# Expert layers of a decoder: slots of tokens routed in groups of four, with deeper buffers and a slot table spread over partitions

## The diff under test

- The routing steps go over groups of slots: six groups of 4, then 2, 2, 2 and 1 (`GROUPS`), in place of pairs.
- Buffers: 16 places for rows and for outputs, 8 for first weights, 4 for second weights, 3 for turned rows and hidden units.
- PE turns rows two slots ahead, and `product2` comes two slots behind `product1`.
- The router's part of the second weights is copied by POOL (`copy_head`), not by ACT. Registers are loaded for four slots at once. The fourth round's `product2` leaves out the 16 router columns.
- The slot table is computed with one slot per partition (16 numbers a row) and spread to all partitions by a matmul with ones, in place of all 31 slots on every partition (496 numbers a row).

```diff
+GROUPS = [range(s, s + 4) for s in range(0, 24, 4)] + [range(s, min(s + 2, SLOTS)) for s in range(24, SLOTS, 2)]
-    RING = 6
+    RING = 8
+    HOLD = 4
-        self.x = sb("x", [128, R, ROW])
+        self.x = sb("x", [128, 16, ROW])
-        self.y = sb("y", [128, R, NE + ROW])
+        self.y = sb("y", [128, 4 * self.HOLD, NE + ROW])
...
     def tensor(self, pe):
         for r in range(ROUNDS):
+            table(r)
             turn_x(r, 0)
+            turn_x(r, 1)
             for s in range(SLOTS):
                 product1(r, s)
-                if s + 1 < SLOTS:
-                    turn_x(r, s + 1)
-                if s:
-                    product2(r, s - 1)
-                if r + 1 < ROUNDS and s >= 3 and s % 2:
-                    ranks(r, (s - 3) // 2)
+                if s + 2 < SLOTS:
+                    turn_x(r, s + 2)
+                for g, slots in enumerate(GROUPS):
+                    if r + 1 < ROUNDS and s == slots[-1] + 4:
+                        ranks(r, g)
+                if s >= 2:
+                    product2(r, s - 2)
...
     def scalar(self, act):
-            if r + 1 < ROUNDS:
-                nc.scalar.copy(self.w2[:, n % 3, :, 0:NE],
-                               P.w2_route[:, bass.ds(e, 1), :, NE * r:NE * r + NE].rearrange("p o j n -> p (o j) n"))
...
     def gpsimd(self, pool):
+            nc.gpsimd.tensor_copy(self.w2[:, s % 4, :, 0:NE],
+                                  P.w2_route[:, bass.ds(e[s % 4], 1), :, NE * r:NE * r + NE]
+                                  .rearrange("p o j n -> p (o j) n")).then_inc(S["headed"], 1)
...
     def vector(self, dve):
         def slot_table(r):
+            own.mark(V.tensor_scalar(ends, last, lane, None, ALU.is_le))
+            own.after(V.scalar_tensor_tensor(out=o, in0=first, scalar=lane, in1=ends, op0=ALU.is_le,
+                                             op1=ALU.subtract))
+            own.mark(V.tensor_reduce(self.found[:, 0:1], ends, AX.X, ALU.add))
...
+            own.mark(V.tensor_copy(self.table[:, 0], ps[:, RANK, 0:SLOTS]))
+            own.after(V.tensor_scalar(self.table[:, 1], ps[:, RANK, SLOTS:2 * SLOTS], float(SLOT), None, ALU.mult))
             dve.sem_inc(S["tabled"], 1)
...
-            own.mark(V.tensor_tensor(ends, by_slot(last), by_expert(slots), ALU.is_le))
-            own.mark(V.tensor_tensor(starts, by_slot(first), by_expert(slots), ALU.is_le))
-            own.mark(V.tensor_reduce(self.found[:, 0], ends, AX.X, ALU.add))
-            own.after(V.tensor_tensor(o, starts, ends, ALU.subtract))
-            own.after(V.tensor_tensor(b, o, by_slot(v), ALU.mult))
-            own.after(V.tensor_reduce(self.found[:, 1], b, AX.X, ALU.add))
...
         for r in range(ROUNDS):
             slot_table(r)
             copy_x(r, 0)
-            for s in range(SLOTS):
-                if s + 1 < SLOTS:
-                    copy_x(r, s + 1)
-                if s % 2 == 0 and s >= 4:
-                    place(r, s // 2 - 2)
-                if s % 2 == 0 and s >= 2:
-                    choose(r, s // 2 - 1)
+            copy_x(r, 1)
+            for s in range(SLOTS + 5):
+                if s + 2 < SLOTS:
+                    copy_x(r, s + 2)
+                for g, slots in enumerate(GROUPS):
+                    if s == slots[-1] + 4:
+                        place(r, g)
+                for g, slots in enumerate(GROUPS):
+                    if s == slots[-1] + 3:
+                        choose(r, g)
```

More of the change, by code:

```diff
@@ L1713, in __init__ @@
         chunks = len(P.loaded)
-        for k in range(self.RING):
+        for k in range(self.HOLD):
             self.S[f"routed{k}"] = P.routed[k]
             self.base[f"routed{k}"] = 16 * TILES if k < chunks else 0
-            if k < chunks:
-                self.S[f"loaded{k}"], self.base[f"loaded{k}"] = P.loaded[k], 48
         for n in NEW_SIGNALS:
@@ L1721, in __init__ @@
             self.base[n] = 0
+        signals = P.streams[1].signals
+        for name, old in (("spread", "wide"), ("shown", "logits"), ("marked", "gate"), ("headed", "proj")):
+            self.S[name], self.base[name] = signals.sem[old], signals.total[old]
+        for k in range(chunks):
+            self.S[f"loaded{k}"], self.base[f"loaded{k}"] = P.loaded[k], 48
         def sb(name, shape, dt=F32):
@@ L1751, in number, with group, group_of, held @@
         return SLOTS * r + s
-    def pair(self, r, p):
-        return PAIRS * r + p
+    def group(self, r, g):
+        return len(GROUPS) * r + g
+    def group_of(self, s):
+        return next(g for g, slots in enumerate(GROUPS) if s in slots)
     def turn(self, r, s):
         return r * len(range(s % self.RING, SLOTS, self.RING)) + s // self.RING
+    def held(self, r, s):
+        g = self.group_of(s)
+        return 4 * (self.group(r, g) % self.HOLD) + s - GROUPS[g].start
+    def routed_to(self, n):
+        k = n % self.HOLD
+        return self.at(f"routed{k}", 16 * sum(len(GROUPS[i % len(GROUPS)]) for i in range(k, n + 1, self.HOLD)))
+    def held_free(self, eng, n):
+        if n >= self.HOLD:
+            eng.wait_ge(self.S[f"routed{n % self.HOLD}"], self.routed_to(n - self.HOLD))
+        else:
+            eng.wait_ge(self.S[f"routed{n}"], self.at(f"routed{n}", 0))
+    def loads(self, eng, row, first, top):
+        _, values = self.nc.values_load_multi_w_load_instructions(
+            self.table[0:1, row, first:min(first + 4, SLOTS)], engines=[eng], min_val=0, max_val=top,
+            skip_runtime_bounds_check_because="slot_table clamps the experts, and rows of slots that hold any follow from "
+                                              "counts of at most NTOK rows")
+        return values
+    def experts_of(self, eng, first):
+        return self.loads(eng, 0, first, NE - 1)
+    def rows_of(self, eng, first):
+        return self.loads(eng, 1, first, NE * NTOK - SLOT)
     def sync(self, sp):
@@ L1761, in sync @@
         R = self.RING
+        SP = mybir.EngineType.SP
         for r in range(ROUNDS):
             sp.wait_ge(S["tabled"], self.at("tabled", r + 1))
-            for k in range(R if r else len(P.loaded)):
-                sp.wait_ge(S[f"routed{k}"], self.at(f"routed{k}", 16 * self.turn(r, k)))
-            for s in range(SLOTS):
[L1767 to L1776, removed]
-                    if r + 1 < ROUNDS:
[L1778 to L1781, removed]
@@ L1782, in sync @@
-        for k in range(R):
-            sp.wait_ge(S[f"routed{k}"], self.at(f"routed{k}", 16 * self.turn(ROUNDS, k)))
+            for first in range(0, SLOTS, 4):
+                slots = range(first, min(first + 4, SLOTS))
+                e, at = self.experts_of(SP, first), self.rows_of(SP, first)
+                if first == 0:
+                    for n in range(self.group(r, 0), self.group(r, 0) + self.HOLD):
+                        self.held_free(sp, n)
+                for s in slots:
+                    k, n = s % R, self.number(r, s)
+                    if s >= R:
+                        sp.wait_ge(S["hid"], self.at("hid", n - R + 1))
+                    sp.dma_start(self.w1[:, k], self.io["w1"][:, bass.ds(e[s % 4], 1), :]
+                                 .rearrange("p o f -> p (o f)")).then_inc(S[f"loaded{k}"], 16)
+                    if s >= 16:
+                        sp.wait_ge(S["turned"], self.at("turned", n - 15))
+                        sp.wait_ge(S["y_out"], self.at("y_out", n - 15))
+                        if r + 1 < ROUNDS:
+                            sp.wait_ge(S["numbered"], self.at("numbered", self.group(r, self.group_of(s - 16)) + 1))
+                        else:
+                            sp.wait_ge(S["placed"], self.at("placed", self.group(r, 0) + s - 15))
+                    sp.dma_start(self.x[:, s % 16], P.rows[r % 2][bass.ds(at[s % 4], SLOT), :])\
+                        .then_inc(S[f"loaded{k}"], 16)
@@ L1784, in sync @@
+        end = self.group(ROUNDS, 0)
+        for n in range(end, end + self.HOLD):
+            self.held_free(sp, n)
         x = P.by_token[0:NTOK, :].rearrange("(t p) d -> p t d", p=128)
@@ L1816, in product2 @@
                 pe.wait_ge(S["y_out"], self.at("y_out", n - 1))
+            elif s == 0:
+                pe.wait_ge(S["marked"], self.at("marked", r + 1))
             for j in range(HC):
-                mm = nc.tensor.matmul(ps[:, Y + s % 2, 0:NE + D], self.h_t[:, s % 2, 128 * j:128 * j + 128],
-                                      self.w2[:, n % 3, j], start=(j == 0), stop=(j == HC - 1))
+                mm = nc.tensor.matmul(ps[:, Y + s % 2, first:NE + D], self.h_t[:, s % 3, 128 * j:128 * j + 128],
+                                      self.w2[:, s % 4, j, first:], start=(j == 0), stop=(j == HC - 1))
@@ new lines, in table @@
+        def table(r):
+            pe.wait_ge(S["spread"], self.at("spread", 2 * r + 1))
+            nc.tensor.matmul(ps[:, RANK, 0:2 * SLOTS], P.all_bf[:], self.spread[:, 0:2].rearrange("p k s -> p (k s)"),
```

(157 more changed lines are left out.)

145 lines of the change are left out of this document (84 added, 61 removed).

## The program it belongs to

```python
def _unipool_layer(xt, router, W1, W2):          # xt 2048 x 128
    logits = xt @ router                         # 16 experts
    probs = jax.nn.softmax(logits, axis=-1)
    w = jnp.max(probs, axis=-1)
    idx = jnp.argmax(probs, axis=-1)
    def body(acc, params):
        w1, w2, i = params                       # 128 x 512, 512 x 128
        h = jax.nn.silu(xt @ w1) @ w2
        sel = jnp.where(idx == i, w, 0.0)
        return (acc + sel[:, None] * h, None)
    out, _ = jax.lax.scan(body, jnp.zeros_like(xt), (W1, W2, jnp.arange(W1.shape[0])))
    return out
def step(carry, router):                         # once for each of 4 routers
    return (_unipool_layer(carry, router, W1, W2), None)
xt, _ = jax.lax.scan(step, xt, routers)
```

## Baseline

| what | value |
|---|---|
| median of 3 runs | 1642.1 us (1641.08 to 1650.75) |
| the profiled execution's own time | 1651.54 us |
| its span in the trace | 1649.8 us |
| mean granted TensorE clock | 0.783 |
| PE busy | 1212.6 us, 74% |
| DVE busy | 904.1 us, 55% |
| ACT busy | 671.8 us, 41% |
| POOL busy | 212.6 us, 13% |
| first turn of rows in the expert part (line 1799) | 1233.8 us after the span's start |

### Profiler output for the unedited kernel

How to read it: one execution, slowest core, us unless ns; L and a number is a source line. 1 busy time by engine, 2 the same in 40 slices (tenths; PEclk the granted TensorE clock), 3 DMA queues, 4 the chain that set the end, 5 groups by cost and what they waited for, 6 DMA issues and landing times. The chain is left out here.

```text
span 1649.8 us, 27389 instructions
## 1 busy us (share of the span) xinstructions
PE 1212.6 (74%) x9493; PEld 876.9 (53%) x9493; DVE 904.1 (55%) x2730; ACT 671.8 (41%) x1303; POOL 212.6 (13%) x318
## 2 busy tenths in 40 slices
PE   5878688566778888786875567788968757588681
PEld 2545454244545655454542345456767757477581
DVE  5665466754475544554677544755345656656412
ACT  3322254352244443222543522444326646366361
POOL 1000000000000001000000000000012323323332
PEclk7678697775589978775886765799559979899796
DMA  9990000000000000000000000000014435355352
GB/s 353 379 392 11 1 2 1 1 1 1 1 0 1 2 7 8 1 1 1 1 1 0 1 1 1 1 2 1 8 30 134 133 97 144 90 142 131 116 166 77
DMA packets 67400, 100.59 MB, mean 61 GB/s; under 512 B 8699, under 2 KB 30715, under 8 KB 66878
## 3 DMA queue, kind: packets, MB, share of 16 engines
q1 hardware_dynamic: 62782, 89.54, 17.4%
q0 software_dynamic: 4480, 9.30, 1.6%
HBM read 54.38 MB, written 44.41 MB: 60 GB/s over the span
## 5 line engine op out<-in xcount | busy, mean ns | idle before, releaser
L594 DVE TENSOR_REDUCE arena<-ps 128x8 f32<-128x512 f32 x128 | 87.7, 685 | 121.6 <-PE ps L492 120.5
L384 POOL TENSOR_SCALAR var<-moments 128x4 f32<-128x4 f32 x44 | 11.2, 255 | 1085.9 <-DVE moments L372 1085.9
L665 ACT ACTIVATE arena<-arena 128x512 f32<-128x512 f32 x128 | 80.5, 630 | 158.7 <-DVE arena L597 158.3
L1807 PE MATMUL ps<-e_x_t,e_w 128*128 128x128 f32 x992 | 142.7, 289 | 3.1 <-DVE e_x_t L1974 3.1
L1818 PE MATMUL ps<-e_w,e_h_t 128*128 128x144 f32 x992 | 143.6, 289 | 0.0
L1807 PEld LDWEIGHTS ps<-e_x_t,e_w 128*128 128x128 f32 x992 | 127.8, 200 | 6.2 <-DVE e_x_t L1974 5.8
L1818 PEld LDWEIGHTS ps<-e_w,e_h_t 128*128 128x128 f32 x992 | 130.0, 192 | 0.0
L1974 DVE COPY e_x_t<-ps 128x128 f32<-128x128 f32 x124 | 36.0, 290 | 159.1 <-PE ps L1799 158.8
L524 PE MATMUL ps<-v_pairs,arena 128*64 128x18 f32 x2048 | 92.4, 227 | 28.2 <-DVE arena L608 22.9
L508 PE MATMUL ps<-causal,ident_bf 128*128 128x512 bf16 x256 | 92.8, 450 | 24.5 <-ACT arena L671 19.7
L1920 POOL DMA_INDIRECT rows<-e_y,e_place x93 | 89.2, 959 | 155.0 <-DVE e_place L2021 140.2
(11 more groups left out here) (422 smaller groups left out, 2388.3 us busy)
## 6 DMA issues: line engine op xcount, KB each, us to landing
rows<-zero SPq DMA_DIRECT2D x128, 260.0 KB, 7.9
e_w<-in_w SPq DMA_DIRECT2D x124, 256.0 KB, 2.8
e_x<-rows SPq DMA_DIRECT2D x124, 65.0 KB, 2.6
w_exp<-in_w SPq DMA_DIRECT2D x1, 4096.0 KB, 19.7
rows<-e_y,e_place POOLq DMA_INDIRECT x93, 3.0
w_exp<-in_cols SPq DMA_DIRECT2D x1, 1328.0 KB, 13.1
w_exp<-in_cols SPq DMA_DIRECT2D x1, 1152.0 KB, 8.1
xt_all<-in_xt SPq DMA_DIRECT2D x4, 256.0 KB, 11.0
```

The source lines that it names most:

```text
L594: own.after(nc.vector.tensor_reduce(mx[:, n % 2], sc, AX.X, ALU.max))
L665: nc.scalar.activation(prob[:, n % 2], prob[:, n % 2], ACT.Exp, scale=scale).then_inc(S["expd"], 1)
L1807: mm = nc.tensor.matmul(ps[:, H + s % 2, 128 * j:128 * j + 128], self.w1[:, s % R, 128 * j:128 * j + 128], self.x_t[:, s % 2], start=True, ...
```

## Expected

It took PE to bind routed rounds at the last round's rate plus rank matmuls, some 78 us. Savings of 27 us in routed rounds, 8 at round starts and 1 in the last sum to 36: 1642 to 1606 us, range 1588 to 1624.

## Measured

The kernel now needs 4.6% less time.

The kernel after takes 1572.2 us (median of 4 runs, 1569.3 to 1577.1) against 1641.6 us before, a ratio of 0.954 with a 95% interval of 0.950 to 0.958: 69.4 us less, where 36 us had been forecast. The profiled execution of before was some 10 us longer than the median of its runs, so the two traces differ by 79.5 us.

The account below looks back on a forecast made before the run.

Parts of the forecast that it names:

- the last round shows what PE alone allows: Routed rounds: PE binds at the last round's 74.7 us plus rank matmuls, some 78 us, saving 9 us in each of three.
- 3 us for ranks: Routed rounds: the rank matmuls on PE add 3 us a round to the last round's rate.
- perhaps 1 us from batched registers: Last round: loading registers in batches gains perhaps 1 us.
- the pairwise routing on DVE, the ring of six, one slot ahead: Routed slots: DVE's routing round trip, the six places it frees and rows turned one slot ahead hold them at 87.2 us.
- nearly always occupied: Mid routed round: DVE, busy 13.0 of 20 us, is nearly always occupied because each short step waits for the one before.
- The gaps between rounds, 2 us less each: Round starts: DVE's table to ACT's release falls from 5.7 us to 3.5 to 4, saving 8 us over four rounds.
- The feared limits: Expert rounds: POOL's extra copy per slot could become the limit, or PE's clock could fall to half within rounds.
- the slow case: Rounds: longer routing blocks make PE wait in bursts, its clock halves, 3 x 8 us more, 1665 us; chance of slower 0.04.

## Review

### Why the prediction was right in direction and half the size

The main cause of the outcome: the kernel before fed and ordered its slots more slowly than TensorE could work on them, and the change removed both limits, so that in mid round TensorE is busy all 20 of 20 us (15.7 before). The first limit was SyncE, which starts the transfers. It loaded two registers for every slot, each with a check of its bounds, and so could start the loads of one slot only every 2.16 to 2.24 us, where TensorE needs 1.98; the new kernel loads registers for four slots at once, without the check, 1.35 us a slot. With the single loads and their checks alone put back into the new kernel it took 1614.2 us instead of 1572.2. How the two share in this was not measured. The second was a loop between TensorE and VectorE, in which VectorE worked out the places of one pair of slots and chose the experts of the next in one block while TensorE waited to rank that choice, that is, to count the rows of each expert. With registers for four slots and a ring of 8 in the old kernel a routed round (one of the three that route their rows for the next) took 81.0 us, and with the order loosened as well 69.0, against 68.5 in the new kernel and 87.5 in the old.

- **The step that failed: "the last round shows what PE alone allows".** The forecast took the last of the four rounds of before, 74.7 us and without routing, as TensorE's floor, because TensorE looked busy 18.9 of 20 us in it, and added 3 us for ranks: 78 us a routed round. The 3 us for ranks were about right: in the new kernel a routed round is 5.6 us longer than the last (68.5 against 62.9), and 2.5 of these are the last round's shorter second product. But the last round was set by SyncE: with registers loaded for four slots at once and unchecked, and nothing else changed in the old kernel, it took 65.0 us. The routed rounds went to 68.5 us, 19 us less each and not 9, which is 57 us in the traces where 27 were forecast.
- **The last round's own gain, "perhaps 1 us from batched registers".** The right part of the change was named and its price missed: it was 11.8 us in the trace, of which the registers and their checks alone, in the old kernel, brought 9.6. Most of the rest fits the last round's second product, which lost 16 of 144 columns: a slot of that round takes 1.90 us in the new kernel and 1.98 in the old one with the new register loads, 2.5 us over 31 slots.
- **What held a routed slot, "the pairwise routing on DVE, the ring of six, one slot ahead".** The routing's round trip was rightly named as a limit, but it was one of two, and its parts were mostly wrong. With pairs put back in the new kernel it took 1574.8 us, with one slot ahead 1581.2 us, neither clear of the new kernel's 1572.2 by its interval (0.953 and 0.958 of before against 0.954, intervals of 0.007 to 0.008 each way). Nor was VectorE "nearly always occupied" at 13.0 of 20 us: with pairs it is busy 16 of 20 us while TensorE is full. What counted was the order of its steps. In the old kernel with the new register loads, the ring from 6 to 8 brought 2.3 us a round.
- **The gaps between rounds, 2 us less each.** They went from 15.4 us to 13.4, as forecast; from the table's first operation to ScalarE's release it is 3.7 us, 6.3 before. The fourth table, ahead of the first round, can't be told: the start of that round moves by more between traces.
- **POOL and the clock.** The feared limits did not come. POOL with the extra copy is busy 12 of 20 us, and the granted clock in mid round is 1.00 as before. (Three times 8 us on 1642 would have made 1666 us for the slow case, not 1665.)

The direction came out for a reason that held in part: the routing's loop was there, and the change took it away. The size missed by the floor, not by noise.

### What to carry to other kernels

Before another stage is taken as an engine's floor, count its instructions in a stretch and look at the engine whose work isn't counted as busy: here the spacing of the load starts on SyncE, 2.24 us against TensorE's 1.98, gave it away. On an engine that starts transfers, look at what stands between two starts: here two register loads and two checks. Loading registers for several slots at once and leaving out the checks (which needs values that cannot leave their bounds) took that engine off the path. And when no engine is full, look for a loop through two engines that work in order, and move a step of it a slot later; that was worth 12 us a round, while taking a quarter off VectorE's busy time in a round (47.8 to 34.9 us) was worth nothing once the rest was in place.

### What the runs showed of the hardware

On SyncE one register load from the table takes 0.27 us and the check of its bounds some 0.26 us more, so two registers add 1.12 us between two transfers (1.64 us in place of 0.52). A load of four registers at once, without check, shows as 0.30 us, and a second one right behind it as 0.87 us, so eight registers add 1.23 us (1.75 in place of 0.52). That is 0.15 us a register in fours against some 0.30 singly, with the checks left aside.

The first turn of rows in the expert part, behind work that the experiments leave alone, started anywhere between 1223.5 and 1240.1 us in the eight traces. The traces of the new kernel with fours and with pairs differ by 5.8 us in all, and 5.2 of them lie ahead of the first round. So a change in a late stage is better read by the lengths of that stage than by the total.
